# A decoder kernel with two attentions, a quantised MLP and a mixture of experts: first transposes queued earlier, slot rows fetched one slot sooner, and token scatters paced by fours

## The edit

Three things change. (1) In the attention's start the transposes of the first keys and queries are issued between the loads of x's last rows, and no longer after all of them, the bias, the output weights and two weight halves; the second keys are split before the first bias is added, the first piece of a weight half is cut later, and the last rows' statistics are taken in the last five steps of a phase instead of all eight. (2) The rows of slot s + 3 are issued ahead of the first weights of slot s + 2 (before: the rows of s + 2 were), and GpSimd copies their owners one slot sooner. (3) The scatter transfers count on two semaphores in turn by fours, and GpSimd waits for the four before the last, where before it waited every eight for all that were sent.

```diff
@@ -266,6 +266,7 @@
             return psum_o if b == NB - 1 and t == 1 else psum_m
 
         PHASES = range(-2, NB + 1)
+        MEASURED_IN = 5
         assert 2 * (NB + 2) == PIECES * CUT_BESIDE_ATTENTION
         LN_BEGIN, LN_END = 6, 6
 
@@ -328,11 +329,18 @@
             load_ctx(0)
             load_mask(0)
             sp.dma_start(X[:, b0:b1, :], x_view[:, b0:b1, :]).then_inc(s_x[1], 16)
+            load_mask(1)
             load_ctx(1)
-            load_mask(1)
-            for c in range(3):
+
+            def load_rows(c):
                 w = (c1 - c0) // 3
                 sp.dma_start(X[:, c0 + c * w:c0 + (c + 1) * w, :], x_view[:, c0 + c * w:c0 + (c + 1) * w, :]).then_inc(s_x[2], 16)
+
+            load_rows(0)
+            turn_k(0)
+            load_rows(1)
+            turn_q(0)
+            load_rows(2)
             sp.dma_start(bo_bc[:], d["L0_xattn_b_out"].rearrange("(a n) -> a n", a=1).to_broadcast([P, D])).then_inc(s_x[2], 16)
             sp.dma_start(woT[:], d["wo0T"].rearrange("(k p) e -> p k e", p=P)).then_inc(s_x[2], 16)
 
@@ -342,7 +350,7 @@
             for B in PHASES:
                 if real(B + 1):
                     turn_mask(B + 1)
-                if real(B + 2):
+                if real(B + 2) and B > -2:
                     turn_k(B + 2)
                     turn_q(B + 2)
                 if real(B + 1):
@@ -427,20 +435,23 @@
             for B in PHASES:
                 if real(B + 2):
                     set_live(B + 2)
-                if B >= -1:
+                if B >= 0:
                     cut_piece(pool, g.cut, 2 * (B + 1))
                 if real(B + 1):
                     values(B + 1)
                 if real(B + 2):
                     split_q(B + 2)
                 if B == -2:
+                    split_k(B + 3)
                     for s in range(2):
                         pool.memset(v_ones[s][:, :, :, DH:VW], 1.0).then_inc(s_set, 1)
+                if B == -1:
+                    cut_piece(pool, g.cut, 0)
                 if real(B + 2):
                     add_bias(B + 2)
                 if B >= -1:
                     cut_piece(pool, g.cut, 2 * (B + 1) + 1)
-                if real(B + 3):
+                if real(B + 3) and B > -2:
                     split_k(B + 3)
             pool.wait_ge(g.mlp["scaled"], 1)
             pool.tensor_scalar(g.mlp["w2q"][:], g.mlp["w2"][:].rearrange("p k f -> p (k f)"), ROUND, ROUND, ALU.add, ALU.subtract).then_inc(g.mlp["w2_rounded"], 1)
@@ -850,10 +861,11 @@
                         v.wait_ge(s_x[1], 16)
                         measure(*GROUPS[1])
                         norm_begin(1)
-                    if B == -1:
+                    if B == -1 and hp >= HP - MEASURED_IN:
                         v.wait_ge(s_x[2], 80)
                         lo, hi = GROUPS[2]
-                        measure(lo + (hi - lo) * hp // HP, lo + (hi - lo) * (hp + 1) // HP)
+                        step = hp - (HP - MEASURED_IN)
+                        measure(lo + (hi - lo) * step // MEASURED_IN, lo + (hi - lo) * (step + 1) // MEASURED_IN)
                     if B == -1 and hp == HP - 1:
                         norm_begin(2)
 
@@ -1739,7 +1751,8 @@
         e_meta = sem("row_ends_ready")
         e_pos = sem("positions_ready")
         e_slot = sem("slot_experts_ready")
-        e_sc = sem("rows_scattered")
+        e_sc = [sem(f"rows_scattered{i}") for i in range(2)]
+        FLIGHT = 4
         e_w1 = [sem(f"moe_w1_in{i}") for i in range(2)]
         e_w2 = [sem(f"moe_w2_in{i}") for i in range(2)]
         e_r = [sem(f"moe_rows_in{i}") for i in range(2)]
@@ -1859,7 +1872,8 @@
             second_weights(0, 0)
             for c in range(CHUNKS - 4):
                 store_shared(c)
-            sp.wait_ge(e_sc, 16 * PICKS * NT)
+            for i in range(2):
+                sp.wait_ge(e_sc[i], 8 * PICKS * NT)
             slot_rows(0, 0)
             slot_rows(0, 1)
             for c in range(CHUNKS - 4, CHUNKS):
@@ -1867,9 +1881,11 @@
             first_weights(0, 1)
             second_weights(0, 1)
 
+            slot_rows(0, 2)
             for s in range(NSLOT - 1):
+                if s + 3 < NSLOT:
+                    slot_rows(*divmod(s + 3, PERIOD))
                 if s + 2 < NSLOT:
-                    slot_rows(*divmod(s + 2, PERIOD))
                     first_weights(*divmod(s + 2, PERIOD))
                 if s >= 1:
                     second_weights(*divmod(s + 1, PERIOD))
@@ -1885,14 +1901,14 @@
             pool.wait_ge(e_meta, 2)
             pool.wait_ge(e_pos, PICKS)
             pool.wait_ge(e_zero, 16)
-            PAUSE = 8
             for T in range(NT):
                 for q in range(PICKS):
                     sent = PICKS * T + q
-                    if sent and sent % PAUSE == 0:
-                        pool.wait_ge(e_sc, 16 * sent)
+                    flight = sent // FLIGHT
+                    if flight >= 2 and sent % FLIGHT == 0:
+                        pool.wait_ge(e_sc[flight % 2], 16 * FLIGHT * (flight // 2))
                     pool.indirect_dma_start(out=slots_x, out_offset=bass.IndirectOffsetOnAxis(ap=pos[q][:, T:T + 1], axis=0),
-                                            in_=xn[:, T, :], in_offset=None).then_inc(e_sc, 16)
+                                            in_=xn[:, T, :], in_offset=None).then_inc(e_sc[flight % 2], 16)
 
             def own(s):
                 p, n = s % 2, tiles(s)
@@ -1912,9 +1928,10 @@
             own(0)
             own(1)
             pool.wait_ge(e_out, 16 * CHUNKS)
+            own(2)
             for s in range(NSLOT):
-                if s + 2 < NSLOT:
-                    own(s + 2)
+                if s + 3 < NSLOT:
+                    own(s + 3)
                 add_rows(s)
             pool.wait_ge(e_sa, 16 * TILES)
 
```

## The program it belongs to

```python
x = x + xattn0(ctx, ctx, layernorm(x), mask)        # 16 heads of 16, masked softmax, W_out
x = x + ffn0(layernorm(x))                          # 8-bit quantised MLP, 256 -> 1024 -> 256
x = x + xattn1(layernorm(x), ctx, ctx)              # autocorrelation over FFTs, top 5 lags
x = x + moe(layernorm(x))                           # shared expert + 8 experts, top 2 of 8

def moe(x):                                         # 4096 tokens
    shared = gelu(x @ Wfc_s + bfc_s) @ Wproj_s + bproj_s
    p, i = top_k(softmax(x @ Wr), 2); p = p / sum(p)
    routed = sum over e of (gelu(x @ Wfc[e] + bfc[e]) @ Wproj[e] + bproj[e]) * gate[:, e]
    return shared + routed
```

## The kernel as it stood

| | before |
|---|---|
| median of 3 runs | 1292.04 us (1291.15 to 1297.92) |
| the profiled execution's own time | 1290.28 us |
| its span | 1288.5 us |
| PE busy | 1138.7 us (88%) |
| PE weight load busy | 862.2 us (67%) |
| DVE busy | 836.7 us (65%) |
| ACT busy | 587.5 us (46%) |
| POOL busy | 576.0 us (45%) |
| mean granted TensorE clock | 0.961 |

### Its profile

How to read it: one execution, slowest core, us unless ns; L and a number is a source line. 1 busy time by engine, 2 the same in 40 slices (tenths; PEclk the granted TensorE clock), 3 DMA queues, 4 the chain that set the end, 5 groups by cost and what they waited for, 6 DMA issues and landing times. The chain is left out here.

```text
span 1288.5 us, 27824 instructions
## 1 busy us (share of the span) xinstructions
PE 1138.7 (88%) x9970; PEld 862.2 (67%) x9970; DVE 836.7 (65%) x2627; ACT 587.5 (46%) x1065; POOL 576.0 (45%) x644
## 2 busy tenths in 40 slices
PE   0699999998677979979569999998999999999996
PEld 0144444444323658867458888887898888988895
DVE  4999999998697742237364686555656565666663
ACT  1288888887544723235028433333333343433331
POOL 6487778786540047966000006660233323333333
PEclk9999999999699989999677999999999999999998
DMA  9478877875420035620449033326989899888884
GB/s 287 84 175 164 179 170 169 163 163 176 132 66 2 1 98 172 201 116 1 132 135 239 4 112 112 113 101 219 274 246 282 252 273 266 270 262 257 270 260 99
DMA packets 180758, 215.66 MB, mean 167 GB/s; under 512 B 91936, under 2 KB 163488, under 8 KB 168112
## 3 DMA queue, kind: packets, MB, share of 16 engines
q1 hardware_dynamic: 167360, 197.42, 52.9%
q0 software_dynamic: 13296, 16.92, 6.7%
HBM read 143.86 MB, written 50.38 MB: 151 GB/s over the span
## 5 line engine op out<-in xcount | busy, mean ns | idle before, releaser
L2056 PE MATMUL banks<-moe_w,moe_hT 128*128 128x256 f16 x2472 | 278.5, 273 | 0.0
L2056 PEld LDWEIGHTS banks<-moe_w,moe_hT 128*128 128x128 f16 x2472 | 241.6, 98 | 27.9
L1965 ACT ACTIVATE moe_hf<-banks,moe_b 128x256 f32<-128x256 f32 (+1 forms) x440 | 178.5, 457 | 170.2 <-PE banks L2043 169.2
L1908 POOL DMA_INDIRECT out_x<-moe_y,slot_owner x71 | 116.9, 1646 | 270.7 <-DMA out_x<-moe_y,slot_owner 163.8
L747 DVE CUSTOM_DVE_ANT_0 masked<-banks,mask_bias 128x256 f32<-128x256 f32 x512 | 185.9, 420 | 30.7 <-PE banks L569 27.0
L2043 PE MATMUL banks<-moe_rT,moe_w 128*128 128x256 f16 (+1 forms) x1872 | 194.3, 264 | 0.0
L2043 PEld LDWEIGHTS banks<-moe_rT,moe_w 128*128 128x128 f16 x1872 | 170.4, 98 | 17.9
L479 ACT ACTIVATE probsT<-banks 128x1024 f32<-128x1024 f32 x128 | 130.7, 1021 | 48.8 <-PE banks L600 48.8
L2177 DVE TENSOR_TENSOR moe_hT<-moe_hf,moe_hT 128x512 f16<-128x512 f32 (+1 forms) x220 | 145.4, 661 | 7.6
L569 PE MATMUL banks<-kT,qT 48*128 48x256 f16 x512 | 92.2, 285 | 48.5 <-DMA qT<-q_split 30.0
L1894 POOL DMA_INDIRECT slots_x<-moe_xn,pos x64 | 64.1, 1002 | 140.7 <-DVE pos L2255 109.6
(11 more groups left out here) (336 smaller groups left out, 1783.1 us busy)
## 6 DMA issues: line engine op xcount, KB each, us to landing
moe_w<-moe_halves SPq DMA_DIRECT2D x80, 1024.0 KB, 5.1
moe_halves<-half_parts SPq DMA_DIRECT2D x18, 1024.0 KB, 6.2
slots_x<-empty_row SPq DMA_DIRECT2D x1, 9230.0 KB, 47.5
moe_rows<-slots_x SPq DMA_DIRECT2D x32, 260.0 KB, 6.5
half_rows<-in_L_ffn_Wfc SPq DMA_DIRECT2D x8, 1024.0 KB, 8.5
half_rows<-in_L_ffn_Wproj SPq DMA_DIRECT2D x8, 1024.0 KB, 8.4
moe_b<-in_L_ffn_bproj SPq DMA_DIRECT2D x39, 128.0 KB, 6.2
ctx_rows<-in_ctx SPq DMA_DIRECT2D x16, 256.0 KB, 3.1
```

The source lines that it names most:

```text
L1908: pool.indirect_dma_start(out=out_rows, out_offset=bass.IndirectOffsetOnAxis(ap=owner[:, s, t:t + 1], axis=0), in_=y[s % 2][:, t, :], in_o ...
L1965: ins = act.activation(hf[p][:, j, 0:width], src, ACT.Gelu_apprx_tanh, bias=b1[buffer][:, j:j + 1], scale=1.0 / WSCALE)
L2056: ins = pe.matmul(OUT[p][:, t * D:(t + 1) * D], hT[p][:, x, j, t * P:(t + 1) * P], w2[buffer][:, w, j, :], start=(j == 0 and (w, x) == PAR ...
```

## Expected

The prediction took TensorE's waits at the start and in the routed slots to set the end: 9 (start) + 6 (slots) + 1 (scatter) = 16 us off 1292, or 1276 us, range 1268 to 1286.

## On the chip

The kernel now needs 1.2% less time.

| | before | after |
|---|---|---|
| median, runs of this comparison | 1291.6 us (1287.57 to 1297.92, 4 runs) | 1275.26 us (1272.1 to 1277.78, 4 runs) |
| ratio of the runs | | 0.9877, 95% interval 0.9853 to 0.9900 |
| profiled execution's own time, span | 1290.28, 1288.5 us | 1272.1, 1270.3 us |
| PE, DVE, ACT, POOL busy | 1138.7, 836.7, 587.5, 576.0 us | 1129.6, 837.6, 588.2, 573.2 us |

A forecast was written before the change was run, and what follows sets the result against it.

The forecast's parts named there:

- The start: Attention's start: query transpose near 20 us, first matmul about 10 us sooner, later transposes still ready; 9 us kept.
- The slots: Routed slots: fetching rows one slot sooner removes most of TensorE's 8.4 us of waits, adds leave little room; 6 us kept.
- The scatter: Scatter beside the shared expert: loses seven pauses of about 1.8 us, ends some 13 us sooner; 1 us kept.
- The way to the other side: Slower case, 0.06: row loads delay weight loads half a microsecond in 39 slots, start's gain lost in second phase; 1300 us.

## Review

### Why the prediction was right, and where its reasons were not

The time is 1275.26 us, 1276 us was predicted. The main cause is that two waits of TensorE became shorter: 9.1 us at the start, where the first matmul begins at 20.93 us instead of 30.01, and about 7 us in the routed slots, where TensorE had waited ten times for a slot's rows. Alone, the start's changes give a ratio of 0.9931 (8.9 us, interval 5.5 to 12.3), the slot rows' 0.9937 (8.1 us, 4.9 to 11.3), both together 0.9884 (15.0 us, 10.8 to 19.1), and the scatter's new pacing 0.9992, which is nothing that can be measured. That the forecast came within 1 us is in part luck: the intervals of the two parts are 6 to 7 us wide, and the start's reason was incomplete.

**The start: right in size within the interval, one reason missing.** The prediction put 9 us on the place of the first key and query transposes in the queue, and held that the loads moved behind them would cost nothing, since the next transposes were ready in time. Alone, the start's changes measured 8.9 us by the ratio, but the medians differ by 5.5 us only. (In the new order two of x's loads of 1 MB stand ahead of the query transpose, not one.) With the transfers' order changed and nothing else, the first matmul does come at 21.64 us, but the kernel gains only 2.3 us (ratio 0.9982, 0.9965 to 1.0000). The moved loads hold x's last rows, the bias and the output weights, and VectorE's statistics wait for all of them at the first step of the phase: 4.93 us of standing, and first masked scores at 48.1 us instead of 41.97. What keeps the lead is the rest of the start's changes: the statistics' move to the last five steps, GpSimd's earlier split of the second keys and its later cut of a weight piece. Which of these does how much was not tried apart; the trace with the order alone points to the statistics, for TensorE waits there for VectorE (6.08 us) and not for the second keys.

**The slots: right mechanism, a term somewhat small.** The prediction put 6 us there, because the adds into the output seemed to leave no room: with two issues and a wait of some 6.6 us they nearly fill a slot. Measured alone it is 8.1 us (4.9 to 11.3), so 6 us lies within the interval. In four traces with the rows in their new place the time from the shared expert's first output to the last slot's outputs is 560.9 to 561.6 us, in four without it 565.8 to 572.8. Between the traces of before and after that is 6.6 us, of which the listed waits for rows make 4.1 (8.4 to 4.3); where the rest comes from is not shown. The adds do get tighter (with the slot rows alone changed GpSimd waits 198.9 us for them instead of 163.8), yet TensorE was busy for 361.85 of 362 us. TensorE's rows were late through the queue: VectorE's taking of an output lets SyncE issue the second weights, and the rows stood behind these. At one half slot (128 rows) VectorE had itself waited for an add's landing; at the next one, with the rows issued at 1084.27 us, it had waited only for TensorE. With the rows issued ahead, TensorE is busy for 355.00 of 355 us from 892 us on, where it was for 347.09 of 352. Changing SyncE's order without GpSimd's earlier copy of the owners gives 7.2 us (4.5 to 9.9), so the order is the cause. The Trainium skill, page "DMA: Bandwidth & Descriptors", section "Anatomy of one DMA — SWDGE (gpsimd) path", says that DMA engines do not wait on semaphores and that the wait stands on the issuing sequencer; the trace agrees: about one half slot the rows went out at 1084.27 us, just after the second weights at 1083.30, and with the order changed at 1075.24, ahead of both weights.

**The scatter: right to count it for next to nothing.** It ended some 12 us sooner, and TensorE was busy with the shared expert until then. The prediction kept 1 us for the wait of 0.86 us before the first rows. With the scatter's pacing alone changed it measures 1.0 us (-1.2 to 3.2). The trace of that kernel shows the wait gone and another grown: the third slot's rows, issued behind the last stores of the shared output and the second slot's weights, are issued at 877.66 us instead of 879.06 and waited for 3.86 us instead of 2.78, and from the last shared outputs to the first outputs of the first slot it takes 29.5 us as before.

**The way to the other side** was that earlier row loads hold up the weights behind them, half a microsecond per slot, and that the start's gain is lost in the second phase. They do not: at the same DMA share (0.88) TensorE has no gap left from 892 us on, and the lead at the first masked scores is 8.9 us. Its sum was also off: 39 times half a microsecond and the start's 9 us on top of 1276 are 1304.5 us, not 1300.

What stays open: the lead grows from 8.6 to 11.7 us between the attention's last masked scores and the MLP's second product. That stretch took 87.5 us at a mean granted clock of 0.87 before and 84.4 us at 0.93 after. The clock there was 0.92 or 0.93 in all three kernels with the whole start changed and 0.85 to 0.87 in four of the five without; in the fifth, with the start as before, it was 0.92. One execution of each is compared, and executions of the kernel before spread from 1286.67 to 1297.92 us, so whether the new start brings this about is not shown.

### What to carry to other kernels

On a queue that works in order, sort the transfers by when their buffers come free and when they are needed, not by kind: a small load behind another load's wait inherits that wait. When a load is moved back, look for everything that waits for it on one shared semaphore; here, with the order alone changed, 2.3 us of gain were left of the 8.9 that the start gives with the waiting work moved back too. Read a pacing wait by what the bottleneck engine does until it ends: 14 us of pauses in the scatter were worth nothing that could be measured (1.0 us, -1.2 to 3.2).

### What the runs showed of the hardware

The time in which SyncE issues two DMA transposes of the same size went with what was queued ahead of them. In four kernels with the start as before it was 9.7 to 9.9 us for the first keys, behind some 5 MB of loads, and 2.69 us for the first queries right behind these (from about 25 us on). In four kernels with the new order, between loads of 1 MB, it was 4.0 to 5.9 us. What came after was issued only then: the queries' transposes started at 25.36 us, where the keys' ended at 25.31.
